# One transfer of a streamed matrix cut into 112, 8 and 8 rows, in a graph layer with residual and layer norm on one core

### Which function is being tuned?

```python
support = x @ weight                    # x: 4096 x 64
mask = (adj != 0)
rank = cumsum(mask, axis=1)
deg = rank[:, -1:]
k = minimum(deg, 100)
pos = rank - (deg - k)
w = mask * where(pos > 0, 0.5 ** (k - pos), 0.0)
out = layernorm(x + (w @ support + bias))   # over the 64 features
```

### What was edited?

The third transfer becomes three, one after the other on the same queue: 112 rows, 8 rows and 8 rows. The two small ones have a semaphore each, and VectorE waits for all three before it marks the piece. By the description of the change, both small ones fall on the same eight DMA engines, so that these get nine rows of the piece and the other eight get seven, where each had eight. Bytes and layout stay.

```diff
+    UNEVEN = 2
...
+        rest_in = [sem(f"rest_in{n}") for n in range(2)]
...
-                sp.dma_start(adj_sb[:, slot:slot + size].rearrange("p s e -> p (s e)"),
-                             adj[(first - CH) * P * C:(first - CH + size) * P * C].rearrange("(p e) -> p e", p=P)
-                             ).then_inc(adj_in[n % ARRIVALS], 16)
+                dst = adj_sb[:, slot:slot + size].rearrange("p s e -> p (s e)")
+                src = adj[(first - CH) * P * C:(first - CH + size) * P * C].rearrange("(p e) -> p e", p=P)
+                if n == UNEVEN:
+                    sp.dma_start(dst[:P - 16], src[:P - 16]).then_inc(adj_in[n % ARRIVALS], 16)
+                    sp.dma_start(dst[P - 16:P - 8], src[P - 16:P - 8]).then_inc(rest_in[0], 16)
+                    sp.dma_start(dst[P - 8:], src[P - 8:]).then_inc(rest_in[1], 16)
+                else:
+                    sp.dma_start(dst, src).then_inc(adj_in[n % ARRIVALS], 16)
...
                 dve.wait_ge(adj_in[n % ARRIVALS], 16 * (n // ARRIVALS + 1))
+                if n == UNEVEN:
+                    dve.wait_ge(rest_in[0], 16)
+                    dve.wait_ge(rest_in[1], 16)
```

### Where does the old version spend its time?

One profiled execution on the slowest core, in us unless ns is written; L12 is line 12 of the kernel. 1 busy time (PEld: TensorE's weight loads), 2 busy tenths in 40 slices (PEclk: granted clock), 3 DMA queues, 4 the chain that ended last, 5 costly groups with the idle time before them and its releaser, 6 DMA issues.

```text
span 180.9 us, 3792 instructions
## 1 busy us (share of the span) xinstructions
PE 165.1 (91%) x1400; PEld 83.4 (46%) x1400; DVE 147.6 (82%) x247; ACT 152.4 (84%) x155; POOL 14.9 (8%) x34
## 2 busy tenths in 40 slices
PE   7979969999999999999999999999989899999930
PEld 2765634534354455555444444455434354454420
DVE  4796979897999789988877777998868778998782
ACT  3279966969699699999989988899978779999953
POOL 6000000000000000000000000000000005980040
PEclk9999999999999999999999999999999999999996
DMA  5999999999999999999999999999999999996105
GB/s 181 421 440 427 435 424 427 433 417 435 424 422 431 424 427 424 435 415 427 435 417 438 420 431 404 422 422 420 417 420 417 426 416 411 405 409 252 62 0 174
DMA packets 8738, 70.04 MB, mean 387 GB/s; under 512 B 913, under 2 KB 1937, under 8 KB 3857
## 3 DMA queue, kind: packets, MB, share of 16 engines
q1 hardware_dynamic: 8448, 69.55, 92.2%
q10 hardware_dynamic: 272, 0.26, 0.4%
HBM read 68.76 MB, written 1.05 MB: 386 GB/s over the span
## 4 chain that ended last, share of the span: by engine, by line
DMA 46%; PE 39%; DVE 6%; issue 2%; ACT 2%; SPq 2%; POOLq 1%; POOL 0%; DVEq 0%
DMA adj_sb<-in_adj_dram 46%; PE sums L310 21%; PE bits L291 14%; DVE marks L431 4%; PE sums L274 4%; ACT y L407 1%; DVE marks L439 1%; POOLq L104 1%; SPq L201 1%; ACT weights L373 1%; DVE ss L478 0%; ACT sq L388 0%; PE sums L320 0%; DVE rest L452 0%; SPq L196 0%
## 5 line engine op out<-in xcount | busy, mean ns | idle before, releaser
L373 ACT ACTIVATE weights<-bits,start 128x1024 int16<-128x1024 f32 x128 | 138.6, 1111 | 15.9 <-PE bits L291 14.6
L310 PE MATMUL sums<-weights,parts 128*64 128x512 bf16 x792 | 107.5, 379 | 0.0
L431 DVE TENSOR_SCALAR marks<-adj_sb 128x2048 bf16<-128x2048 f32 (+1 forms) x70 | 78.6, 1123 | 12.0 <-issue 10.8
L291 PE MATMUL bits<-marks,rule 128*64 128x512 bf16 x528 | 79.7, 381 | 7.2 <-DVE marks L439 5.5
L310 PEld LDWEIGHTS sums<-weights,parts 128*64 128x64 bf16 x792 | 45.9, 110 | 39.5
L439 DVE TENSOR_SCALAR marks<-weights 1x1024 int16<-1x1024 int16 x128 | 49.9, 417 | 12.4 <-ACT weights L373 4.5
L291 PEld LDWEIGHTS bits<-marks,rule 128*64 128x64 bf16 x528 | 28.5, 110 | 43.9 <-DVE marks L439 16.1
L249 POOL TENSOR_TENSOR sq<-sq 128x256 f32<-128x256 f32 (+5 forms) x6 | 6.5, 1084 | 147.7 <-ACT sq L388 147.3
L274 PE MATMUL sums<-xT_sb,centre 128*64 128x512 f32 x16 | 7.5, 1029 | 0.0
L362 ACT ACTIVATE support<-sums,scale 128x512 f32<-128x512 f32 x4 | 2.7, 687 | 5.5 <-PE sums L268 5.5
L326 PE MATMUL bits<-warm 128*128 128x512 bf16 x12 | 5.3, 632 | 1.2 <-DVE warm L455 1.2
(11 more groups left out here) (53 smaller groups left out, 28.6 us busy)
## 6 DMA issues: line engine op xcount, KB each, us to landing
adj_sb<-in_adj_dram SPq DMA_DIRECT2D x20, 2048.0 KB, 20.1
adj_sb<-in_adj_dram SPq DMA_DIRECT2D x18, 1024.0 KB, 21.6
adj_sb<-in_adj_dram SPq DMA_DIRECT2D x12, 512.0 KB, 19.6
out_dram<-y SPq DMA_DIRECT2D x3, 256.0 KB, 2.2
xT_sb<-in_xwb_dram SPq DMA_DIRECT2D x1, 571.5 KB, 5.7
xT_sb<-in_xwb_dram SPq DMA_DIRECT2D x1, 526.0 KB, 3.9
last_sb<-in_adj_last_dram SPq DMA_DIRECT2D x1, 512.0 KB, 4.7
out_dram<-y ACTq DMA_DIRECT2D x1, 256.0 KB, 2.7
```

The lines of the kernel that those rows point to most:

```text
L291: last = mm(bits[rows, s % 2, lo:lo + H], rule[:, rows], marks[s // 2 % MRING][:, m:m + H], start=True, stop=True)
L310: last = mm(sums[h * D:(h + 1) * D, c], parts[:, k, u, a], w[:, h * H:(h + 1) * H], start=(b == NB - 1 and a == 0), stop=(b == 0 and a == ...
L373: nc.scalar.activation(weights[s % WRING][:, 0:width], bits[:, s % 2, 0:width], ACT.Relu, bias=b0[:, 0:1]).then_inc(weighed, 1)
L431: v.tensor_scalar(marks[s // 2 % MRING][:, lo:lo + size * C], adj_sb[:, slot:slot + size].rearrange("p s e -> p (s e)"), 0.0, None, ALU.no ...
```

### How fast was the old version?

| what | before |
|---|---|
| time, median of 3 runs | 182.44 us (182.39 to 182.47) |
| profiled execution | 182.67 us, span 180.9 us |
| TensorE busy | 165.1 us (91% of the span) |
| VectorE busy | 147.6 us (82%) |
| ScalarE busy | 152.4 us (84%) |
| DMA queue of SyncE | 69.55 MB, 92.2% of the 16 engines' span |
| HBM rate over the span | 386 GB/s |
| the chain that ended last | DMA 46%, PE 39%, DVE 6%, the rest 9% |

### What was expected?

The prediction took the matrix stream over sixteen busy DMA engines to bound the kernel. Likeliest case: 182.44 - 0.6 (late engines relieved of a row) + 0.2 (not itemised) = 182.0 us, range 181.4 to 183.1 us.

### What happened to the run time?

New time over old: 1.0368, so slower.

The change makes the kernel slower: 189.02 us (188.22 to 190.45) against 182.36 us (182.25 to 182.47) for the kernel before, 6 runs each. The ratio is 1.0368, with a 95% interval of 1.0346 to 1.0390, so 6.7 us more.

What follows compares the result with a forecast made beforehand.

Steps and rivals of the forecast that it cites:

- The stream bounds the kernel: Whole kernel: sixteen DMA engines stream the matrix without a gap, share 1.01 at 419 GB/s; the chain follows transfers until about 150 us.
- A row of 16 KB is 0.6 us on an engine, wherever it is moved: Third piece: one row moves from each of eight engines to the other eight, at 26 GB/s each, 0.6 us a row.
- The 112 rows are harmless: Third piece's large transfer: the prediction names no cost for it; the piece may land half a microsecond later, swallowed by later waits.
- Two more issues and two more waits cost nothing that shows: SyncE's queue and the waits on the third piece: the additions cost nothing that shows, as the queue is deep.
- Late engines relieved of a row end the kernel earlier: Behind the third piece: if the late engines are among the relieved, every landing and the end come up to 0.6 us earlier.
- The strongest way to the slow side: Behind the third piece: late engines get nine rows, every later landing slips by a row, 182.44 + 0.6 = 183.0 us.

### Why was the prediction wrong?

The main cause of the 6.7 us is where in SBUF the small transfers write. While the two transfers of 8 rows write eight neighbouring partitions each, the stream falls to about a quarter of its rate: about 4 us of the loss. The transfer of 112 rows before them runs slow as well, for about 2 us, and why it does is not isolated. With two added 8-row transfers to neighbouring partitions the kernel took 187.56 us, and with the same transfers to partitions four apart (0, 4, ... 28 and 1, 5, ... 29) 183.44 us, where the kernel before took 182.40. In the stretch from 18 to 23 us of the changed kernel the stream moved 108 GB/s, before 426, at 7.8 instead of 26 GB/s for each busy engine.

Step by step:

- **The stream bounds the kernel: held.** The DMA engines were busy without a gap before (share 1.01), and in the changed kernel the long transfers still lead the chain behind 100 us. With the same cut on the fifteenth piece, at about 70 us, where TensorE had work for ten more microseconds, the kernel took 190.39 us. What the stream lost was not made up in either kernel.
- **A row of 16 KB is 0.6 us on an engine, wherever it is moved: this step failed, and with it the forecast.** The 26 GB/s came from transfers of 128 rows, and the prediction took it for a property of the engine. It also depends on which partitions a transfer writes: with the same small transfers the stream moved 111 GB/s to neighbouring partitions and 416 to spread ones. The prediction put half a microsecond on the third piece, to be swallowed by later waits; it was marked 6.7 us later, and the last step still 6.5 us later. Spread over partitions, two more rows on eight engines (eight by the description of the change) cost 1.0 us (183.44 us, against 1.2 us by the price), so the price is about right for spread rows.
- **The 112 rows are harmless: failed as well, and unspoken.** They were taken for seven eighths of a full transfer, at the full rate. In the changed kernel the stream ran at 295 GB/s from 12 to 18 us, before at 429; a transfer of 112 rows added behind a whole third piece made the kernel 7.4 us slower (189.76 us), of which its bytes explain 4.3. Why they are slow, no run shows.
- **Two more issues and two more waits cost nothing that shows: held.** The third piece in three transfers by columns, each over all 128 partitions, with the three semaphores, took 182.60 us, 1.0011 of before. The queue was deep: a 2048 KB piece landed 20.1 us after its issue (median, before), about four times the 4.9 us that its bytes take at 426 GB/s.
- **Late engines relieved of a row end the kernel earlier: no gain showed.** In the tail of the changed kernel the share goes from full to 0.10 in some 4.5 us, before in some 3.5 us. Whether the engines with seven rows are the late ones, and whether the late ones set every wait, the trace doesn't say, as it names no engine; the longer tail speaks for the opposite. Even all of the forecast 0.6 us would drown in the loss.
- **The strongest way to the slow side was priced at 183.0 us.** That was the late engines getting nine rows, the same 0.6 us with the other sign, and so both sides of the forecast rested on the one rate that failed. With 112 rows and one transfer of 16, an even deal by the count of rows, the kernel still took 187.30 us: the unevenness is not the main cost. As a small term behind it this case fits, as worked out below.

A busy engine moved 26 GB/s in full transfers, 90 / (0.82 x 16) = 6.9 GB/s in the slowest two microseconds with the added neighbouring rows and 111 / (0.95 x 16) = 7.3 GB/s over five, and 442 / (1.06 x 16) = 26 GB/s with the spread ones. So neighbouring rows took it to about a quarter of its rate. These are means over all sixteen engines, and why neighbouring rows are slow, no run here shows.

How the loss adds up: the two profiled executions are 6.5 us apart (spans 187.4 and 180.9 us). The bytes that the stream was short of between 12 and 24 us are 5.9 us at its full rate, about 2 of them in the 112 rows ((429 - 295) x 6 / 426) and the other 4 behind. The rest is 0.6 us. It is the size of one row of 16 KB on one engine, and by the author's estimate it would come from the uneven deal if the engines that end last are among those with nine rows: the tail drew out by about 1 us, and with 112 rows and one transfer of 16, an even deal by the count of rows, a shortage of 4.4 us made the profiled execution 4.2 us longer, with no rest. That fits, and no run isolates it.

TensorE's clock doesn't show as part of the rest. TensorE had no work from 19.3 to 25.95 us and then ran at the 0.50 level until about 29.5 us, with four counting matmuls in 1.06 instead of about 0.6 us. Yet VectorE marked the fourth piece at 29.08 instead of 23.73 us, 5.3 us later and so less than the stream had lost; and near 150 us, where the chain runs over a landing in both kernels, it was 6.1 us behind (156.68 against 150.59 us). The last 0.4 us of shift came behind that, with the clock at its full level (1.00 at 168 us).

### What carries over to other kernels?

A DMA engine's rate, read from transfers over all 128 partitions, need not hold for others: 26 GB/s here, and 7.3 with the added rows in neighbouring partitions. Before a transfer is cut by rows, ask which partitions each part will write. Here three transfers by columns cost 0.2 us (182.60 us), and small transfers to spread rows left the stream at 416 GB/s. A DMA share near full beside falling GB/s (0.87 at 108 GB/s) was the sign here that the packets took longer, and the stream, which had no slack, did not get the time back by the end (189.02 us, and 190.39 us with the cut at about 70 us).

### What did the runs show of the hardware beyond that?

The slow stretch isn't confined to the eight engines that the small transfers use by the description of the change. Were the other eight at their 26 GB/s, they alone would move some 210 GB/s; the stream moved 108 in the changed kernel, and 111 with the added neighbouring rows, at a share of 0.87 and 0.95. So, by this estimate, more than eight engines were slow; why, no run here shows.

A transfer of 112 rows, seven for each of sixteen engines if they are dealt evenly, was no safe cut here either: 267 to 295 GB/s in place of some 425.
